# Second node stage of a four-layer graph network: table loads ahead of the stores, and VectorE alternating between two chunks

**Profile.** How to read it: one execution, slowest core, us unless ns; L and a number is a source line. 1 busy time by engine, 2 the same in 40 slices (tenths; PEclk the granted TensorE clock), 3 DMA queues, 4 the chain that set the end, 5 groups by cost and what they waited for, 6 DMA issues and landing times.

```text
span 4204.8 us, 67872 instructions
## 1 busy us (share of the span) xinstructions
PE 2192.7 (52%) x17349; PEld 1822.9 (43%) x17350; DVE 2481.3 (59%) x6799; ACT 669.0 (16%) x1652; POOL 1858.3 (44%) x1973
## 2 busy tenths in 40 slices
PE   3667999600576777744444452234468842334520
PEld 2456999600465556532222232233457731233310
DVE  6454555588776667734333345555577755556788
ACT  1400000155221111202222220000023310000021
POOL 0267776300588888840000006777700047777200
PEclk9855555555556666766666675555555555555765
DMA  4734443211678889831111211111101111111013
GB/s 117 244 95 121 120 112 96 69 59 49 142 129 144 151 156 169 158 63 68 68 71 71 75 60 23 19 19 19 18 19 30 30 26 19 19 19 18 6 33 59
DMA packets 593862, 313.56 MB, mean 75 GB/s; under 512 B 481512, under 2 KB 547095, under 8 KB 593784
## 3 DMA queue, kind: packets, MB, share of 16 engines
q1 hardware_dynamic: 499144, 266.59, 23.3%
q0 software_dynamic: 94080, 45.66, 9.7%
q10 hardware_dynamic: 560, 0.40, 0.0%
HBM read 185.76 MB, written 126.71 MB: 74 GB/s over the span
## 4 chain that ended last, share of the span: by engine, by line
DVE 14%; DMA 12%; issue 11%; PE 10%; POOL 5%; ACT 2%; DVEq 1%; POOLq 1%; SPq 1%; ACTq 0%
DMA A<-tab,idx 11%; POOL A L728 4%; PE psum L1319 4%; PE psum L1370 2%; DMA ACC<-agg 2%; DVE A L1860 1%; PE psum L1331 1%; DVE A L1857 1%; PE psum L1418 1%; ACT A L1061 1%; PE psum L1314 1%; PE psum L1342 1%; DVE A L1868 1%; POOL idx L718 1%; ACT X L1090 1%
## 5 line engine op out<-in xcount | busy, mean ns | idle before, releaser
L728 POOL DMA_INDIRECT A<-tab,idx x1176 | 1141.3, 971 | 419.0 <-issue 283.2
L819 POOL DMA_INDIRECT agg<-ACC x392 | 613.4, 1565 | 152.9 <-issue 131.2
L1808 DVE TENSOR_TENSOR ACC<-ACC,psum 128x98 f32 (+5 forms) x1176 | 357.5, 304 | 371.9 <-PE psum L1219 189.1
L1219 PE MATMUL psum<-A 128*128 128x49 f32 x2320 | 523.0, 414 | 68.6 <-DVE A L1781 43.0
L1219 PEld LDWEIGHTS psum<-A 128*128 128x128 f32 x2320 | 505.6, 330 | 86.0 <-DVE A L1781 55.7
L1370 PE MATMUL psum<-A,oneh 128*128 128x48 bf16 x6960 | 346.5, 214 | 364.4 <-DVE A L1798 360.2
L718 POOL COPY idx<-gsrc 128x4 int32 (+1 forms) x294 | 60.3, 205 | 1048.6 <-issue 693.6
L1370 PEld LDWEIGHTS psum<-A,oneh 128*128 128x128 bf16 x6960 | 323.6, 116 | 377.1 <-issue 377.1
L1367 PE MATMUL psum<-oneb,oneh 128*128 128x1 bf16 x1160 | 176.7, 179 | 356.7 <-DVE A L1798 354.2
L1367 PEld LDWEIGHTS psum<-oneb,oneh 128*128 128x128 bf16 x1160 | 137.8, 119 | 370.4 <-issue 340.5
L1784 DVE TENSOR_SCALAR oneh<-iota,relc 128x256 bf16<-128x256 f16 (+2 forms) x784 | 203.9, 328 | 102.3 <-DVE ACC L1808 62.6
(11 more groups left out here) (314 smaller groups left out, 4145.6 us busy)
## 6 DMA issues: line engine op xcount, KB each, us to landing
agg<-A SPq DMA_DIRECT2D x196, 200.0 KB
ACC<-agg SPq DMA_DIRECT2D x112, 350.0 KB, 5.2
A<-srcrow SPq DMA_DIRECT2D x49, 512.0 KB
A<-tab,idx POOLq DMA_INDIRECT x1176, 2.4
tab<-ACC SPq DMA_DIRECT2D x49, 324.0 KB, 2.2
tabh<-oneh SPq DMA_DIRECT2D x28, 504.0 KB, 2.9
A<-relrow SPq DMA_DIRECT2D x49, 256.0 KB
ACC<-tabh SPq DMA_DIRECT2D x15, 720.0 KB
```

Of the source, the lines that this page charges most:

```text
L728: pool.indirect_dma_start(to(g * Q + k), None, table[:, :], bass.IndirectOffsetOnAxis(ap=idx[:, g, k:k + 1], axis=0)).then_inc(s_ga[g * Q ...
L819: pool.indirect_dma_start(aggs[k][:, :], bass.IndirectOffsetOnAxis(ap=tgt[o][:, k:k + 1], axis=0), osum[o][:, k, 0:C1], None, compute_op=A ...
L1219: mm = pe.matmul(psum[:, 2 * g + k // 2, at:at + C0], oneh0[:, g * Q + k, tile[w]], gat[:, g * Q + k, 0:C0], start=True, stop=True)
L1808: link(V.tensor_tensor(a, a, ps, ALU.add))
```

**Starting point.**

| | before |
|---|---|
| time, median of 3 | 4207.9 us (4206.36 to 4210.23) |
| the profiled execution: time / span | 4206.54 us / 4204.8 us |
| VectorE busy | 2481.3 us (59%) |
| TensorE busy (matmul) | 2192.7 us (52%) |
| GpSimd busy | 1858.3 us (44%) |
| ScalarE busy | 669.0 us (16%) |
| this stage, first and last `row_mean` reduction (L2050) start | 1879.6 and 2515.6 us |
| VectorE idle ahead of L2050, in total | 352.2 us, 14 times |
| stage's stores (L650), issue to landing, median | 2.2 us |
| stage's loads (L646), issue to landing, median | 5.2 us |
| DMA in 2185.0 to 2236.3 us | 19% of the 16 engines' time, 69 GB/s |

**Reference program.**

```python
# L1, node part: agg and tot are segment sums over the edges
agg = agg / jnp.clip(tot, 1e-08, None)[:, None]
x1 = h + agg
mu = jnp.mean(x1, axis=-1, keepdims=True)
var = jnp.mean(jnp.square(x1 - mu), axis=-1, keepdims=True)
l1 = (x1 - mu) / jnp.sqrt(var + LN_EPS) * gamma + beta
# residual and second norm around the layer
x = _layernorm(h + l1, axis=-1)
# L2 then gathers x[src] * rsqrt(max(out_deg, 1)) from a table
```

**Change tried.** SP issues the loads of the first two pairs ahead of the loop; in the loop, the loads of pair q stand in front of the stores of pair q - 2 (before: loads of pair q + 1 in front of the stores of pair q). On VectorE the functions of a stage become generators, and `together` takes one instruction of each in turn; `link` (record the instruction and wait for it at once) becomes `step`, a `yield`, and `need` (wait for it), so that the other chunk's instruction lies between.

```diff
-            load_a(0, 0)
-            load_a(1, 1)
-            with sp.Fori(0, NC // 2 - 1) as q:
-                load_a(q * 2 + 2, 0)
-                load_a(q * 2 + 3, 1)
-                store_a(q * 2, 0)
-                store_a(q * 2 + 1, 1)
-            store_a(NC - 2, 0)
-            store_a(NC - 1, 1)
+            for c in range(0, 4, 2):
+                load_a(c, 0)
+                load_a(c + 1, 1)
+            with sp.Fori(2, NC // 2) as q:
+                load_a(q * 2, 0)
+                load_a(q * 2 + 1, 1)
+                store_a(q * 2 - 4, 0)
+                store_a(q * 2 - 3, 1)
+            for c in range(NC - 4, NC, 2):
+                store_a(c, 0)
+                store_a(c + 1, 1)
...
             def row_mean(c, s):
                 dve.wait_ge(s_r1, c + 1)
-                link(V.tensor_reduce(halved(smb[s][1]), plain(s), AX.X, ALU.add))
-                link(V.tensor_scalar(smb[s][0], smb[s][1], 1.0 / H, None, ALU.mult))
+                v = step(V.tensor_reduce(halved(smb[s][1]), plain(s), AX.X, ALU.add))
+                yield
+                need(v)
+                v = step(V.tensor_scalar(smb[s][0], smb[s][1], 1.0 / H, None, ALU.mult))
+                yield
+                need(v)
...
             def centred(c, s):
                 t = sums_(s)
                 dve.wait_ge(s_zd, c + 1)
-                link(V.tensor_reduce(halved(sma[s][1]), t, AX.X, ALU.add))
-                link(V.tensor_scalar(sma[s][1], sma[s][1], 1.0 / H, None, ALU.mult))
+                v = step(V.tensor_reduce(halved(sma[s][1]), t, AX.X, ALU.add))
+                yield
+                need(v)
+                v = step(V.tensor_scalar(sma[s][1], sma[s][1], 1.0 / H, None, ALU.mult))
+                yield
+                need(v)
...
-                for s in range(2 if b else 0):
-                    row_mean(c - 2 + s, s)
-                for f in (weighted, centred) if a else ():
-                    for s in range(2):
-                        f(c + s, s)
-                for f in (second_var, second_out) if b else ():
-                    for s in range(2):
-                        f(c - 2 + s, s)
-                for f in (first_var, first_out) if a else ():
-                    for s in range(2):
-                        f(c + s, s)
+                if b:
+                    together(row_mean(c - 2, 0), row_mean(c - 1, 1))
+                if a:
+                    together(weighted(c, 0), weighted(c + 1, 1))
+                    together(centred(c, 0), centred(c + 1, 1))
+                if b:
+                    together(second_var(c - 2, 0), second_var(c - 1, 1))
+                    together(second_out(c - 2, 0), second_out(c - 1, 1))
+                if a:
+                    together(first_var(c, 0), first_var(c + 1, 1))
+                    together(first_out(c, 0), first_out(c + 1, 1))
```

More of the change, by code:

```diff
@@ L2061, in weighted @@
                 note(V.tensor_scalar(sma[s][5], t[:, :, 1], 1.0, None, ALU.max))
-                link(V.tensor_scalar(sma[s][0], t[:, :, 0], 1e-8, None, ALU.max))
+                v = step(V.tensor_scalar(sma[s][0], t[:, :, 0], 1e-8, None, ALU.max))
+                yield
+                need(v)
                 tick(c)
@@ L2076, in second_var @@
                 V.tensor_reduce(smb[s][1], v3(sqb[s]), AX.X, ALU.add).then_inc(s_va, 1)
+                yield
             def second_out(c, s):
                 dve.wait_ge(s_sd, c * 2 + 3 - s)
-                link(V.reciprocal(smb[s][0], smb[s][2]))
+                v = step(V.reciprocal(smb[s][0], smb[s][2]))
+                yield
+                need(v)
                 tick(c)
@@ L2086, in first_var @@
                 dve.wait_ge(s_qa, c + 1)
-                link(V.tensor_reduce(sma[s][3], v3(wsq[s]), AX.X, ALU.add))
+                v = step(V.tensor_reduce(sma[s][3], v3(wsq[s]), AX.X, ALU.add))
+                yield
+                need(v)
                 V.tensor_tensor(sma[s][1], sma[s][3], sma[s][2], ALU.add).then_inc(s_va, 1)
@@ L2091, in first_out @@
                 dve.wait_ge(s_sd, c * 2 + 1 - s)
-                link(V.reciprocal(sma[s][3], sma[s][2]))
-                link(V.tensor_tensor(v3(yrow[s]), v3(yrow[s]), bc(sma[s][3]), ALU.mult))
+                v = step(V.reciprocal(sma[s][3], sma[s][2]))
+                yield
+                need(v)
+                v = step(V.tensor_tensor(v3(yrow[s]), v3(yrow[s]), bc(sma[s][3]), ALU.mult))
+                yield
+                need(v)
                 V.tensor_tensor(v3(yrow[s]), v3(yrow[s]), vec(vecs[0]), ALU.mult).then_inc(s_y1, 1)
```

**Outcome.** New time over old: 0.9377, so faster.

The changed kernel takes 3947.49 us (median of 4 runs, 3938.32 to 3950.2) against 4208.15 us before (4 runs, 4206.36 to 4210.23). The ratio is 0.9377, 95% interval 0.936 to 0.9393: 260.7 us less.

A forecast was written before the change was run, and what follows sets the result against it. The second node stage was taken as bound by a serial ring of waits, not an engine; turns falling from 51.4 to 28.5 us save 22.9 us in each of 12, 275 us together, giving 3933 us, range 3880 to 3990.

The forecast's parts named there:

- The old turn as one serial ring: Second node stage: a 51.4 us pair turn is serial; next loads wait behind stores, stores behind ScalarE's casts, sums behind loads.
- The 24.7 us given for each wait: Second node stage: TensorE waits for loads 13 times, 321.1 us in total, taken as 24.7 us each.
- Loads land before they are wanted: Second node stage: loads issued at the end of turn q-1 land 8.4 us later, before sums may start at 10.3 us.
- The new ring: Second node stage, without load waits: row mean, weighting, centring, sums, output bank preparation and first output sum make 28.5 us.
- The price of alternation at the centring: Second node stage: the other chunk's instructions in front delay the first chunk's centring by about 1.2 us a turn.
- The bubbles that alternation closes: Second node stage: VectorE's own 22 us a turn hide under the new ring, so closing its idle gaps gains little.
- The strongest way to a slower time: Second node stage: loads still held behind store waits, centring 1.2 us later in 13 turns, 4224 us; slower given 0.03.

**Why the prediction was right, and which term of it was mis-sized.**

The prediction was 3933 us with a range of 3880 to 3990; measured 3947.49 us. The main cause of the outcome is the new order of SP's transfers: with the loads of pair q in front of the stores of pair q - 2, and nothing alternated, the kernel took 3901.07 us against 4207.26 us, 306 us less, and with the alternation alone 4208.48 us, no change. The alternation takes 46 us back from it (3947.49 against 3901.07 us).

- **The old turn as one serial ring (casts, stores, loads, sums), 51.4 us: right.** Twelve turns were 50.9 us each. With SP's transfers back in the old order and VectorE alternating, TensorE waited for loads 13 times, 319.6 us, as much as the 321.1 us of before. The half microsecond too much in this term, read from one turn instead of twelve, is 5 us of the miss. The 24.7 us given for each wait was a misreading that the sum did not use: one of the 13 waits is 45.6 us and lies ahead of the stage's first sums, the other twelve are 23.0 us each.
- **Loads land before they are wanted: right.** In the changed kernel no wait for loads is left in the turns. With TensorE summing three tables of four, and the same loads (one run), the turn fell from 29.3 to 26.5 us: TensorE's sums are in the chain that sets it, the transfers are not.
- **The new ring, 28.5 us (centring 11.5, sums 13, output banks 2.7, first output sum 1.3): close in its parts, 29.3 us measured.** In the mean the sums started 11.8 us into a turn and took 13.4 us, and the rest took 4.2 us. The 0.8 us too little is some 10 us of the miss over 12 turns.
- **The price of alternation at the centring, 1.2 us a turn: the mis-sized term.** The prediction counted only that the first chunk is centred later. The price is (29.3 - 25.6) = 3.7 us a turn, 46 us in all. With only the centring put back to one chunk after the other, the kernel took 3902.12 us, so the whole price is paid there. About 1.4 us of it is the later start that I had counted: with the new order of transfers alone the sums start 10.4 us into a turn, in the changed kernel 11.3 to 12.3 us. The larger part, about 2.4 us, is the clock, which I had not tied to the alternation: TensorE pauses 1.97 us ahead of the sums, the granted clock (1.00 is 2.4 GHz) is 0.50 for 3 to 5.3 us of them in the two turns that were looked at, and they take 12.6 to 14.3 us instead of 10.9 to 11.2 us. Seven filler matmuls in that pause brought the sums back to 10.9 us and the kernel from 3947.49 to 3923.4 us, though the sums began no earlier. And with nothing alternated but the sums made to wait for the second chunk's centring, the pause came back (2.10 and 2.46 us), the clock behind it was 0.51 for 5 us, and the kernel took 3964.79 us. The total still came out near because I had taken 13 us for the sums: without the pause they take 11.0 us, so this term was some 2 us too long, and it covered most of what the price of the alternation was too short. That the two errors cancel is luck.
- **The bubbles that alternation closes are worth little: right.** Alternation in all functions but the centring, on top of SP's order, gave 3902.12 us against 3901.07 us without any. VectorE was busy for 18.0 us of a turn of 28.4 us.
- **The strongest way to a slower time, loads no earlier than before and 4224 us, did not occur.** In SP's queue the loads of the next pair still stand behind stores, but behind those of a pair whose casts end in the turn before.

The Trainium skill's page "TensorE: Matmul & The Clock Gate", section "HAM oscillation — how this bites in real kernels", describes a loop in which each burst of matmuls is shorter than the wait for the transfer behind it, and which loses the fast clock in every turn and pays for it each time. The traces of the kernel before agree: TensorE waited 23.0 us for loads behind weighted sums of 4 to 5 us in every turn, and in one of them the granted clock was 0.64 over the first chunk's sums (2216.30 to 2224.80 us) and 1.00 behind them. In the changed kernel the wait is for VectorE, and at 1.97 us it is shorter than the burst ahead of it (4.22 us); the clock is lost there too, as the sums take 12.6 to 14.3 us behind the pause and 10.9 us with it filled.

**What to carry to other kernels.**

In a loop where one queue issues loads and stores in order, look at which wait stands in front of each load: a store that waits for the end of the turn turns every load behind it into part of the chain, and putting each pair's loads in front of one more pair of stores was worth 306 us here, with the work of every engine as it was. Alternating two chunks instruction by instruction closes short waits of one engine, but it finishes the first chunk almost as late as the second; where another engine waits for the first chunk alone, keep that function in sequence. And price a pause of TensorE by the later start plus the slower sums behind it: here the first was about 1.4 us a turn and the second about 2.4 us.

**What was not expected of the hardware.**

Behind a pause of 1.97 us of TensorE, in one turn, the granted clock was 1.00 over the pause and for the next microsecond, and then 0.50 for 3 us of matmuls; in the next turn it was 0.50 before the pause, over it, and for the 5.3 us behind it. With nothing alternated and a pause of 2.46 us it went from 1.00 over the pause to 0.51 in the 5 us behind it. Adding 7 matmuls (1.40 us of busy time) made the kernel 24 us faster, with the sums at 1.00. That filling a pause speeds the instructions behind it was seen in this stage only.
